# A transformer block on Trainium2: the FFN matrix M made behind the first group's attention, the rotation in three operations, and four tiles at once in the last tail

**Trace summary.** How to read it: one execution, slowest core, us unless ns; L and a number is a source line. 1 busy time by engine, 2 the same in 40 slices (tenths; PEclk the granted TensorE clock), 3 DMA queues, 4 the chain that set the end, 5 groups by cost and what they waited for, 6 DMA issues and landing times.

```text
span 942.2 us, 12402 instructions; the slowest of 8 cores (935.7 to 942.2 us)
## 1 busy us (share of the span) xinstructions
PE 826.1 (88%) x3538; PEld 333.8 (35%) x3609; DVE 539.4 (57%) x592; ACT 561.1 (60%) x581; POOL 224.6 (24%) x333
## 2 busy tenths in 40 slices
PE   2866599999697999999999999999999999997742
PEld 0322144444232333334444444444444444442210
DVE  4521341588688555555756565675665666565451
ACT  0310265000002999999988988988888989883000
POOL 0024831001010000000231342232233123213354
PEclk9886599999898999999999999999999999997875
DMA  8981496837734100000111020111011110110311
GB/s 239 295 121 27 83 247 117 112 78 94 111 65 70 54 1 1 1 1 1 34 57 34 24 49 31 34 35 57 23 34 46 34 35 25 55 34 37 76 56 56
DMA packets 80805, 60.87 MB, mean 65 GB/s; under 512 B 68963, under 2 KB 69220, under 8 KB 79716
## 3 DMA queue, kind: packets, MB, share of 16 engines
q1 hardware_dynamic: 76230, 51.43, 22.4%
q0 software_dynamic: 4512, 8.65, 6.6%
HBM read 43.56 MB, written 8.39 MB: 55 GB/s over the span
## 4 chain that ended last, share of the span: by engine, by line
PE 71%; DVE 13%; DMA 7%; issue 3%; POOL 3%; ACT 1%; SPq 1%; DVEq 0%; POOLq 0%; ACTq 0%
PE psA L508 25%; PE psB L527 23%; PE psB L554 5%; PE psB L584 5%; DMA U<-hr 4%; PE psA L398 3%; PE psA L465 3%; PE psB L465 3%; DMA U<-wim 3%; DVE x1g L686 2%; DVE x1g L681 2%; DVE hr L682 2%; DVE hr L687 2%; POOL x1g L347 1%; DVE hr L689 1%
## 5 line engine op out<-in xcount | busy, mean ns | idle before, releaser
L816 ACT ACTIVATE xs<-psA 128x1024 bf16<-128x1024 f32 x512 | 508.6, 1023 | 178.9 <-PE psA L508 167.4
L508 PE MATMUL psA<-hr,U 128*128 128x512 bf16 x1003 | 300.6, 379 | 7.2 <-DVE hr L689 3.5
L527 PE MATMUL psB<-xs,U 128*128 128x512 bf16 x1005 | 301.1, 380 | 3.8 <-DVE hr L689 2.8
L715 DVE RECIPROCAL rec<-psB 64x512 f32<-64x512 f32 x64 | 214.7, 3355 | 150.3 <-PE psB L527 149.4
L527 PEld LDWEIGHTS psB<-xs,U 128*128 128x128 bf16 x1024 | 99.4, 97 | 125.3 <-issue 6.1
L508 PEld LDWEIGHTS psA<-hr,U 128*128 128x128 bf16 x1024 | 84.5, 97 | 160.0 <-issue 95.6
L465 PE MATMUL psA<-W,U 128*128 128x512 bf16 x376 | 88.4, 389 | 20.4 <-DMA U<-hr 10.8
L584 PE MATMUL psB<-Msb,hr 128*128 128x512 bf16 x234 | 78.1, 400 | 17.4 <-DMA hr<-hr 17.2
L300 POOL TENSOR_SCALAR vv<-mv 128x1 f32<-128x1 f32 x64 | 14.3, 223 | 323.5 <-DVE mv L667 322.0
L465 PE MATMUL psB<-W,U 128*128 128x512 bf16 x376 | 84.7, 379 | 2.1 <-DVE hr L689 1.7
L325 POOL COPY hr<-U 64x512 bf16<-64x512 bf16 x64 | 38.8, 607 | 198.7 <-PE psA L508 159.6
(11 more groups left out here) (97 smaller groups left out, 474.4 us busy)
## 6 DMA issues: line engine op xcount, KB each, us to landing
xs<-x SPq DMA_DIRECT2D x32, 512.0 KB, 5.0
out<-x1g SPq DMA_DIRECT2D x16, 512.0 KB, 2.6
U<-wrm SPq DMA_DIRECT2D x4, 1024.0 KB, 19.2
U<-wim SPq DMA_DIRECT2D x4, 1024.0 KB, 21.7
W<-wvt POOLq DMA_DIRECT2D x1, 2048.0 KB, 18.5
W<-wkpt POOLq DMA_DIRECT2D x1, 2048.0 KB, 17.2
W<-wqpt POOLq DMA_DIRECT2D x1, 2048.0 KB, 19.1
W<-wot POOLq DMA_DIRECT2D x1, 2048.0 KB, 21.8
```

The costliest lines, as they stand in the source:

```text
L508: ins = e.matmul(ps[:, 512 * k:512 * k + 512], U1[:, T * (h // 2) + 128 * kt:T * (h // 2) + 128 * kt + 128], qz[:, QG * (hc % NB):QG * (hc ...
L527: ins = e.matmul(pv, U2[:, o:o + 128], PT[:, 1024 * (i % NB) + 512 * k:1024 * (i % NB) + 512 * k + 512], start=(kt == 0), stop=(kt == NT - 1))
L715: e.reciprocal(rec[o:o + 64, :], pv[l:l + 64, :]).then_inc(v_rc, 1)
L816: e.activation(slot(PT, i, NB), pss_of(i), AF.Exp, scale=0.125).then_inc(a_exp, 1)
```

**Timings so far.**

| what | before |
|---|---|
| time, median of 3 runs | 943.75 us |
| profiled execution: its own time; span of its slowest core | 944.12 us; 942.2 us |
| spans of the eight cores | 935.7 to 942.2 us |
| busy: TensorE, VectorE, ScalarE, GpSimd | 826.1, 539.4, 561.1, 224.6 us |
| first and last projection matmul (V, K, Q) | 110.5, 292.7 us |
| first and last exponential | 294.0, 855.4 us |
| one VectorE operation over 128x1024 that reads PSUM (L741) | 1,284 ns |
| rotation: four operations that read PSUM, 128x512 each (L681, L682, L686, L687) | 692, 680, 692, 680 ns |
| rotation: two operations in SBUF, 128x512 bf16 each (L684, L689) | 434, 435 ns |
| mean granted TensorE clock, 880 to 900 us; 900 to 942 us | 0.83; 0.61 |

**Reference program.**

```python
def attn(x, Wq, Wk, Wv, Wo):                 # 16 heads of 64
    q, k, v = x @ Wq.T, x @ Wk.T, x @ Wv.T   # q and k then rotated (rope), pairs of features
    att = softmax(q @ k.T * 64 ** -0.5)
    return (att @ v) @ Wo.T
def ffn(x, w_freq_real, w_freq_imag, bias):
    w = complex(w_freq_real, w_freq_imag)
    return real(ifft(fft(x) @ w)) + bias     # linear in x: x @ M + bias
x = x + layernorm(attn(layernorm(x)))
x = x + layernorm(ffn(layernorm(x)))
```

**Change tried.**

- Nothing of M is in front any more. Wv is loaded first, in two halves, and the tiles of x beside it.
- The two rounds of products that make M are cut into 38 pieces of 3 to 5 matmuls ("units", 169 in all), put between steps 12 to 113 of the first group's attention, five units to three steps. Two of the pieces are the columns of width one: 45 and 41 small matmuls. ScalarE copies each piece out of PSUM between its exponentials; VectorE folds the halves of w and forms sums between its normalizations; GpSimd writes M.
- The halves of w come through two buffers of 1 MB, each loaded when the fold before has freed it. The load of Wo moves from after the K projection to after M.
- The rotation is one full-width product with the cosine, one with a signed sine on the swapped halves, and one full-width sum.
- The last tail has one PSUM buffer for each of its four tiles: four projections in a row, then four FFNs. The second normalization is applied by ScalarE, and the last step by ScalarE and VectorE instead of GpSimd.

```diff
+    SIZES = [5, 4, 4, 5] * 4 + [3, 5, 4] + [5, 4, 5, 4] * 4 + [3, 5, 5]
+    FIRST = [sum(SIZES[:k]) for k in range(len(SIZES) + 1)]
+    NPA, NPIECE = 19, len(SIZES)
+    M_START = 12
+    def units_by(i):
+        return max(0, min(FIRST[-1], 5 * (i - M_START + 1) // 3))
...
     def _(e):                                   # sync: loads
-        for db in range(4):
-            for w in range(2):
-                e.dma_start(out=Wm[w][:, 2048 * db:2048 * db + 2048],
-                            in_=wm_h[w][:, 2048 * db:2048 * db + 2048]).then_inc(d_wm[w][db], 16)
...
         for g in range(NT):
             to_rT(g, U1, g)
+            if g == 0:
+                e.wait_ge(a_h, NT)
+                e.dma_start(out=Wm[0], in_=wm_h[0][:, 0:2048]).then_inc(d_wm[0], 16)
...
+        for i in range(NB):
+            e.wait_ge(d_rT[i], 16 * (2 * NT // NB))
+        e.dma_start(out=Wd[0], in_=wd_h[0][:]).then_inc(d_wedge[0], 16)
+        e.dma_start(out=Wd[1], in_=wd_h[1][:]).then_inc(d_wedge[0], 16)
+        e.dma_start(out=Wo1, in_=wo1_h[0][:]).then_inc(d_wedge[0], 16)
+        e.dma_start(out=Ct, in_=ct_h[:]).then_inc(d_p0t, 16)
+        e.dma_start(out=St, in_=st_h[:]).then_inc(d_p0t, 16)
+        e.dma_start(out=Crow, in_=crow_h[:]).then_inc(d_p0t, 16)
+        e.wait_ge(v_fold, 3)
+        e.dma_start(out=Wo1, in_=wo1_h[1][:]).then_inc(d_wedge[1], 16)
+        for b in range(1, 8):
+            if b == 1:
+                e.wait_ge(v_fold, 4 + 2)
+            else:
+                e.wait_ge(v_fold, 4 + 2 * (b - 1))
+            e.dma_start(out=Wm[b % 2], in_=wm_h[b % 2][:, 2048 * (b // 2):2048 * (b // 2) + 2048]).then_inc(d_wm[b % 2], 16)
...
     def _(e):                                   # gpsimd
-        e.wait_ge(d_wm[1][3], 16)
-        wload(W0[:], wv_h, d_wv)
-        e.wait_ge(d_wv, 16)
-        wload(W1[:], wk_h, d_wk)
+        for k in range(2):
+            e.dma_start(out=W0[:].rearrange("p (r c) -> p r c", c=1024)[:, :, 512 * k:512 * k + 512],
+                        in_=wv_h.rearrange("(r p) c -> p r c", p=128)[:, :, 512 * k:512 * k + 512]).then_inc(d_wv[k], 16)
...
+            if g == 3:
+                wload(W1[:], wk_h, d_wk)
...
-        e.wait_ge(t_kp, NT)
-        wload(W1[:], wo_h, d_wo)
+                if qg == 0:
+                    if h in (8, 10, 11, 12):
+                        m_rows((8, 10, 11, 12).index(h))
+                    elif h == 13:
+                        m_edges()               # ends with the load of Wo
...
     def _(e):                                   # tensor
+        def m_part(u):
+            k = sum(1 for f in FIRST[1:] if f <= u)
+            j, ps = u - FIRST[k], psG[k % 2]
+            if j == 0:
+                if k >= 2:
+                    e.wait_ge(a_m, k - 1)
+                if k == 0:
+                    e.wait_ge(d_p0t, 48)
+                    e.wait_ge(v_rope, 2 * NT)
+                if k < 16 and k % 4 == 0:
+                    e.wait_ge(v_fold, 4 + 4 * (k // 4 + 1))
+                if k == NPA:
+                    e.wait_ge(a_m, NPA)
...
         def behind(s):
             phase, u = (s - 136) // 16, (s - 136) % 16
+            if s < 128:
+                for m in range(units_by(s - 1), units_by(s)):
+                    m_part(m)
...
-        for tc in range(3):
+        for tc in range(TCQ):
             for m in range(16):
                 oproj_part(n + tc, m)
-        for m in range(18):
-            ffn_part(n, m)
-        for m in range(16):
-            oproj_part(n + 3, m)
-        for tc in range(1, 4):
+        for tc in range(TCQ):
             for m in range(18):
                 ffn_part(n + tc, m)
...
     def _(e):                                   # vector
-            e.tensor_tensor(sc1, o_in, st, ALU.mult)
-            e.tensor_tensor(e_out, e_in, ct, ALU.mult).then_inc(v_rs, 1)
-            e.wait_ge(v_rs, 3 * r + 1)
-            e.tensor_tensor(e_out, e_out, sc1, ALU.subtract).then_inc(v_rs, 1)
-            e.wait_ge(v_rs, 3 * r + 2)
-            e.tensor_tensor(sc1, o_in, ct, ALU.mult)
-            e.tensor_tensor(o_out, e_in, st, ALU.mult).then_inc(v_rs, 1)
-            e.wait_ge(v_rs, 3 * r + 3)
-            e.tensor_tensor(o_out, o_out, sc1, ALU.add).then_inc(done, 1)
+            e.tensor_tensor(o3, x3, ct, ALU.mult)
+            e.tensor_tensor(s4, x4[:, :, ::-1, :], st.to_broadcast((128, 16, 2, 32)), ALU.mult).then_inc(v_rs, 1)
+            e.wait_ge(v_rs, r + 1)
+            e.tensor_tensor(out_tile, out_tile, rsc, ALU.add).then_inc(done, 1)
...
+        edge_fold(0)
+        fold(0)
+        edge_fold(1)
+        fold(1)                                 # then normalize(0), ...
...
                 normalize(NH * qg + h)
+                if qg == 0:
+                    if h < 3:
+                        fold(2 * h + 2); fold(2 * h + 3)
+                    elif h in (8, 10, 11, 12):
+                        m_quarters((8, 10, 11, 12).index(h))
...
     def _(e):                                   # scalar
             e.activation(slot(PT, i, NB), pss_of(i), AF.Exp, scale=0.125).then_inc(a_exp, 1)
+            for k in range(NPIECE):
+                if units_by(i - 3) < FIRST[k + 1] <= units_by(i - 2):
+                    m_out(k)                    # copies of 128x512 from PSUM
+        for tc in range(TCQ):
+            e.wait_ge(g_nmr, m + 1)
+            e.activation(h2s_of(n + tc), x1l(n + tc), AF.Identity, bias=sl1(nmr, m),
+                         scale=sl1(rstd, m)).then_inc(a_h2, 1)
+        for tc in range(TCQ):
+            e.wait_ge(g_c4, tc + 1)
+            e.activation(y4_of(tc), ps_tail(LASTQ, tc), AF.Identity, bias=sl1(csum, n + tc),
+                         scale=sl1(rstd, ln_of(4, n + tc))).then_inc(a_y4, 1)
```

More of the change, by code:

```diff
@@ L37, in host_constants @@
     cosTt = np.ascontiguousarray(cosT.reshape(NT, 128, 32).transpose(1, 0, 2).reshape(128, NT * 32))
-    sinTt = np.ascontiguousarray(sinT.reshape(NT, 128, 32).transpose(1, 0, 2).reshape(128, NT * 32))
+    sgn = np.concatenate([-sinT, sinT], axis=1)
+    sinTt = np.ascontiguousarray(sgn.reshape(NT, 128, 64).transpose(1, 0, 2).reshape(128, NT * 64))
     ones128 = np.ones((1, 128), dtype=bfd)
@@ L109, in build @@
     d_tab, d_ones = S("d_tab"), S("d_ones")
[L110 to L112 removed]
+    d_p0t, d_wedge = S("d_p0t"), [S("d_wedge0"), S("d_wedge1")]
+    d_wm = [S("d_wm0"), S("d_wm1")]
+    d_wv = [S("d_wv0"), S("d_wv1")]
+    d_wk, d_wq, d_wo, d_bias = S("d_wk"), S("d_wq"), S("d_wo"), S("d_bias")
     d_x = [S(f"d_x{i}") for i in range(NB)]
     d_xr = [S("d_xr0"), S("d_xr1")]
+    d_xl = [S("d_xl0"), S("d_xl1")]
     d_hT = [S(f"d_hT{i}") for i in range(NB)]
@@ L118, in build @@
     d_h2T = [S("d_h2T0"), S("d_h2T1")]
+    d_h2L = [S(f"d_h2L{i}") for i in range(TCQ)]
     d_out = [S(f"d_out{i}") for i in range(NX)]
-    t_xa, t_mb, t_vp, t_kp, t_qp = S("t_xa"), S("t_mb"), S("t_vp"), S("t_kp"), S("t_qp")
+    t_m, t_vp, t_kp, t_qp = S("t_m"), S("t_vp"), S("t_kp"), S("t_qp")
     t_sc, t_pv, t_op, t_ff = S("t_sc"), S("t_pv"), S("t_op"), S("t_ff")
@@ L146, in build @@
+    tabC, tabS = hr[:, 4096:8192], W0[:, 4096:8192]
     Ct, Crow = tabC[:, 0:2052], tabC[0:1, 2056:2569]
     St = tabS[:, 0:2048]
-    F_v = [U0[:, 2048 * i:2048 * i + 2048] for i in range(4)]
-    X_v = [U0[:, 8192 + 2048 * i:8192 + 2048 * i + 2048] for i in range(4)]
+    F_v = [Msb[:, 2048 * i:2048 * i + 2048] for i in range(4)]
+    X_v = [W1[:, 2048 * i:2048 * i + 2048] for i in range(4)]
     Fd_v = [tabC[:, 3200:3204], tabC[:, 3204:3208]]
-    Fo_ee, Fo_oe = tabS[0:1, 2048:2561], tabS[0:1, 2564:3076]
+    Fo = [tabS[0:1, 2048:2561], tabS[0:1, 2564:3076]]
@@ L253, in store @@
             e.dma_start(out=out_t[n], in_=x1l(n)).then_inc(d_out[n % NX], 16)
-        for qg in range(NQG):
+        for qg in range(LASTQ):
             n = TCQ * qg
@@ L261, in _ @@
             store(n + 2); store(n + 3)
+        n = TCQ * LASTQ
+        e.wait_ge(t_pv, NQG * NH * HS)
+        for i in range(2):
+            e.dma_start(out=xr_of(N14 + i), in_=x_t[N14 + i]).then_inc(d_xl[i], 16)
+        for tc in range(TCQ):
+            e.wait_ge(a_h2, tc + 1)
+            e.dma_start(out=h2T_of(n + tc).rearrange("p (c t) -> p c t", t=128),
+                        in_=h2s_of(n + tc).rearrange("p (c j) -> p c j", j=128),
+                        transpose=True).then_inc(d_h2L[tc], 16)
+        for tc in range(TCQ):
+            e.wait_ge(v_last, tc + 1)
+            e.dma_start(out=out_t[n + tc], in_=x1l(n + tc)).then_inc(d_out[(n + tc) % NX], 16)
         for i in range(NX):
@@ L355, in _, with m_rows, m_edges @@
             e.memset(qz[zero:zero + 64, QG * i:QG * i + QG], 0.0).then_inc(g_const, 1)
-            e.wait_ge(g_const, i + 3)
+            e.wait_ge(g_const, NT + i + 2)
         e.dma_start(out=onesb, in_=ones_h[:]).then_inc(d_ones, 16)
         e.dma_start(out=biasb, in_=bias_h[:]).then_inc(d_bias, 16)
+        def m_rows(nb):
```

(223 more changed lines are left out.)

248 lines of the change are left out of this document (89 added, 159 removed).

**Outcome.** Change in run time: -7.4%.

| what | before | after |
|---|---|---|
| time, median | 943.64 us (4 runs) | 873.47 us (4 runs, 872.59 to 874.86) |
| ratio | | 0.9259, 95% interval 0.9241 to 0.9277 |
| profiled execution: its own time; span of its slowest core | 944.12; 942.2 us | 873.29; 871.8 us |
| busy: TensorE, VectorE, ScalarE, GpSimd | 826.1, 539.4, 561.1, 224.6 us | 798.7, 526.8, 575.3, 209.3 us |

The account below looks back on a forecast made before the run. Four stages in a row, each with its own limit: 943.75 - 81 (front) - 15 (rotation) + 43 (attention) - 30 (tail) = about 861 us; since such sums are rarely met in full, it forecast 867 us, range 847 to 893.

Parts of the forecast that it names:

- M in front: Start of the kernel: without M, first matmul near 27 us, V ends near 90 instead of 171.4; about 81 us saved.
- Rotation: K and Q projections: VectorE at 3.3 us a tile falls below TensorE's 3.46, which sets the pace; 15 us saved.
- What attention gives back: First attention group: M's added work costs 32 us and a wait at step 12 costs 11; 43 us lost.
- Tail: Kernel's end: four independent tiles without GpSimd's last passes, 85 us become about 55; 30 us saved.
- The way to a slower kernel: First attention group: ScalarE reloads its table between copies and exponentials, 97 us more, 964 us; slower by over 2%: 0.02.
- The wait at M's start: Attention step 12: first piece waits for loads and folds that begin after Q's transposes have landed; 11 us more.
- Narrow matmuls: M's width-one columns in the first attention group: 86 narrow matmuls add about 8 us to TensorE.

**Why the prediction held, and where it was off.**

**What made the kernel faster.** Three parts, none of which is the whole. With M put back in front and the new rotation and tail kept, the kernel took 896.9 us: moving M is worth 23.4 of the 70.2 us. With the old tail alone put back it took 901.5 us: the tail is worth 28.0. With the six-operation rotation alone put back it took 885.7: 12.2. These sum to 63.6. A sum below the whole means that, on balance, some gain is brought by either of two parts, so that taking one out does not lose it. The stretch of K and Q is such a place, on the profiled cores: it took 126.1 us before, 113.3 with M in front and the new rotation, 117.6 with M moved and the old rotation, and 111.0 with both, so the two put back one by one show only 2.3 and 6.6 of its 15.1 us. No run takes the rest of the 6.6 us apart, and some of it is drift: the median of the kernel before was 943.64, 942.83 and 942.19 us in the three rounds.

**M in front: mis-sized.** The prediction took 81 us off the start, with V's first matmul near 27 us and V's end near 90 instead of 171.4. The first matmul came at 25.7 us, but V ended at 97.5, and before at 167.9: the row at 168.4 us, which was read as V's last, is the first tile of K. The gain was 70.4 us. This term holds 10.6 of the 12.5 us between the sum, 861 us, and the measured 873.5; the forecast of 867 us came nearer by 6 us that were added without a row behind them. The step that failed is the time of V once it had begun. The forecast left 63 us for it, 8 more than 16 tiles of 3.46 us; it took 71.8, which is 16.5 more. The second tile's transpose, 28.8 us long, left TensorE idle for 10.7 of them. The other 5.8 went on the first two V tiles, with 16 matmuls in 6.38 us each where later tiles take 6.91 for 32. In the second tile the granted clock was 0.56, near the lower of the two levels, 1.2 GHz; in the first it is recorded as 1.00, so the trace does not explain that tile's pace. The transpose shared the DMA engines with Wv, Wk and x; in the kernel before, with Wv and Wk landed, the second tile's took 6.6 us. With the load of Wk begun some 20 us later the first gap went, another transpose took 21.4 us, and the time stayed at 872.5 us. The Trainium skill states on the page "DMA: Bandwidth & Descriptors", section "Issuing engines are not separate DMA queues", that transfers run on the same 16 DMA engines and interleave whichever engine started them; the trace agrees, since GpSimd's weight load held up SyncE's transposes.

**Rotation: the pace right, the 15 us in part for another reason.** The forecast was that TensorE would set the pace of K and Q at 3.46 us a tile, and 15 us less. From the end of V to the first exponential it was 126.1 us and is 111.0; 32 tiles of 3.46 us are 110.6, so the pace is as forecast. But with the old rotation alone put back this stretch took 117.6 us: 6.6 of the 15.1 us need the new rotation, and 8.5 came without it. No run takes these 8.5 apart; what is gone is the load of Wo, beside which a transpose took 18.9 us before, and a wait of TensorE of 7.7 us. The new rotation also shortens the first steps of attention: cut at the last rotation, as the forecast was with its 300 us, the stage went from 132.4 to 113.9 us, 18.5 less. The three operations sum to 3.07 us, less than the 3.3 assumed, which does not matter as VectorE is not the limit.

**What attention gives back: the right total, by two errors that cancelled.** The forecast was 43 us: 32 for a first group in which TensorE needs 131 us for the 101 steps with M and ScalarE 125, taken as 136 in place of 104, and 11 for a wait ahead of the first piece. Attention grew by 45.5 us. The first group went from 128.9 to 175.2 us, first exponential to last; the other three, counted from last exponential to last exponential, took 142.7 to 145.0 us each before and 142.7 to 144.5 after. The wait was 12.1 us, and the 101 steps took 137.1 us without it, close to the 136. Before they took 97.1 us and not 104, since an exponential started every 0.96 us there and not every 1.02. So M cost 40 us in these steps, not 32. This did not show because the first twelve steps, of which the sum for attention had nothing, went from 18.5 to 11.4 us. Before, TensorE waited in them for the last rotations (waits of 290 to 315 us):

```profile
PE psA L508 <- DVE hr L689: 3.5, 2, 3.2
PE psB L527 <- DVE hr L689: 2.8, 1, 2.8
```

That TensorE sets the pace was right: with most of M's matmuls left out, and the copies kept, the kernel fell to 850.1 us, and TensorE then waited for ScalarE 16 times, 6.5 us in all. That each engine waits for the other in turn, the reason given for 136 instead of 131, is not what the trace shows: in the changed kernel TensorE waited for ScalarE for 1.8 us in all. Against the kernel with M in front and the rest new, the move took 70.3 us off the start and gave 48.7 back in attention (559.2 to 607.9 us). M's work was moved off its waits and its low clock, not off TensorE: in front, TensorE had been busy for 60.4 of 110.5 us, at a granted clock of 0.78.

**Tail: right.** 30 us were forecast, 30.4 came (85.8 to 55.4); with the old tail alone put back it was 84.9 again. The granted clock behind the last exponential is 0.84 instead of 0.70 (windows of 817.0 to 871.8 and 857.0 to 942.2 us).

**The way to a slower kernel did not occur.** It was that ScalarE would load a table at each change between copy and exponential, 76 loads of 1.28 us. The trace after has one load. The Trainium skill says on the page "ScalarE: Activation LUTs", section "Table sets: the hidden batching unit", that cheap functions such as copy and identity are in every set; the trace agrees.

**The wait at M's start is not where it seems.** Starting M at step 24 instead of 12 left the time at 871.7 us: TensorE then stood 13.5 us for the first head's normalization, which VectorE does behind the fold that waits for w.

**What to carry to other kernels.**

Work that is moved under a busy stage is not free: price it by the engine that would set the pace there, step by step, and check the next engine behind it; here 48.7 of 70.3 us came back. Where two parts bring the same gain, putting back one at a time understates both. Take the new start of the kernel as a stage of its own, since what now comes first shares the DMA engines with loads that used to have landed. Where a wait ends at an engine whose instructions run in order, look at that engine's order first: shifting the one that waits only moved the wait here (12.1 us became 13.5).

**What the runs showed of the hardware that was not expected.**

- An exponential over 128x1024 is recorded with 1,023 ns, but where ScalarE shows almost no idle time (busy for 84.6 of the 85 us from 324 us on, in the kernel before) one starts every 0.96 us: the records overlap. The forecast had counted 1.02.
- A matmul whose stationary operand has one row costs more than a full one. It starts 0.31 us behind the matmul ahead of it, and the next one starts 0.32 us behind it, where full ones go at 0.216; so it is in nearly all of the 40 such places from 240 to 815 us. From the timeline of TensorE after (start us, us, operation):

```profile
249.09 0.38 PE L458 MATMUL psB<-hr,Msb 128*128 128x512 bf16 x1
249.40 0.39 PE L460 MATMUL psB<-hr,W 1*128 1x512 bf16 x1
249.72 0.61 PE L593 MATMUL psA<-hr,U 128*128 128x512 bf16 x2
```

- Narrow matmuls are cheaper than was assumed: the 45 of M's first columns started from 291.1 to 293.6 us, 57 ns apart, not the 93 of the forecast (8 us for 86).
